# Opening and fill of a two-layer attention kernel on eight cores: load order, placement banks, spectral chain and products of ones

## The edit

- Loads: the second part of w_in0 goes from ScalarE's queue, where it waited for the first part, to SyncE's, ahead of the second half of x. Six 128x128 tables with the centring folded in on the host replace three. The expert weights (4 MB) are issued behind the spectral inputs without waiting for the first maxima, and the small weights behind them.
- Placements: three banks in place of four (the first bank used is 2), spread by a table PLACED_AHEAD over the fill's steps; the q product of the second half goes to bank 3, its low part is computed by GpSimd from a full-precision copy that ScalarE makes.
- The spectral chain: two products of 256 columns and one copy in the fill, three products in the loop's step 1 and one copy; the four steps in the loop's blocks 0 to 3 go, and the norm of the router matrix goes from block 4 to block 0. The values' products and their copy go ahead of the row of maxima.
- Products of ones: those behind the first nine go from the opening and the fill, with keep_streaming altogether.
- The store of the maxima waits for the placement of its own group. The loop's first three scores wait for the last three placements' copies.

```diff
@@ -58,12 +58,13 @@
 W_END = W_GROUP + G
 PLACED = 4 * G
 WARM = 9
+PLACED_AHEAD = ((), (), (3,), (4, 5), (), (6,), (7, 8), (9,), (10, 11), (12,), (), (13,), (14,))
 P_RING = 6
 AHEAD = 12
 NU = H * KB
 JOBS = H
 OW = S // 4
-STAGE = max(2 * G * S + G * KB * 32 + 7 * P,
+STAGE = max(2 * G * S + G * KB * 32 + 10 * P,
             NQ * HP * (QN + KN2) // 2 + (QN + KN2) + NQ * PARTS * (QN + KN2) // 2 + NQ * KN + NT * 8 * 32)
 NS = 2 * NQ
 MAX_ROW = len(PART_PAIRS)
...
@@ -275,7 +278,10 @@
             return n // 3, n % 3 == 0, n % 3 // 2
 
         def placed_bank(n):
-            return bank(n % 4)
+            return bank((n + 2) % 3)
+
+        def q_bank(f):
+            return bank((4, 3)[f])
 
         def placed(n):
 
...
@@ -343,28 +349,25 @@
         @block.sync
         def _(sp):
             sp.dma_start(w0[:, 0:W_FIRST], w_in0[:, 0:W_FIRST]).then_inc(ld_w0, 16)
-            for f in range(NQ):
-                sp.dma_start(x0T[:, f * QN:(f + 1) * QN], x_t[:, f * QN:(f + 1) * QN]).then_inc(ld_x[f], 16)
-            for dst, src in ((cos_sb, c_cos), (sin_sb, c_sin), (nsin_sb, c_nsin), (wre_sb, w_re), (wim_sb, w_im),
-                             (cm[:, 0:P], centre), (ident_sb[:], ident)):
+            sp.dma_start(x0T[:, 0:QN], x_t[:, 0:QN]).then_inc(ld_x[0], 16)
+            sp.dma_start(w0[:, W_FIRST:], w_in0[:, W_FIRST:]).then_inc(ld_more, 16)
+            sp.dma_start(x0T[:, QN:S], x_t[:, QN:S]).then_inc(ld_x[1], 16)
+            for dst, src in ((tables_sb, tables), (wre_sb, w_re), (wim_sb, w_im), (cm[:, 0:P], centre),
+                             (ident_sb[:], ident)):
                 sp.dma_start(dst, src).then_inc(ld_dft, 16)
-
+            for n in range(4):
+                at = slice(n * 4 * WC, (n + 1) * 4 * WC)
+                sp.dma_start(w_raw[:, at], w_exp[:, at]).then_inc(ld_we[n], 16)
             for dst, src in ((sim_sb, sim), (wo_sb, wo), (wout_sb, w_out), (rank_sb, rank), (w1, w_qkv)):
                 sp.dma_start(dst[:], src).then_inc(ld_small, 16)
             sp.dma_start(bias_sb[:], bias.unsqueeze(0).broadcast_to([P, D])).then_inc(ld_small, 16)
             sp.dma_start(gate_sb[:], gates.unsqueeze(0).broadcast_to([P, E])).then_inc(ld_small, 16)
-            sp.wait_ge(max0_ps, 1)
-            for n in range(4):
-                at = slice(n * 4 * WC, (n + 1) * 4 * WC)
-                sp.dma_start(w_raw[:, at], w_exp[:, at]).then_inc(ld_we[n], 16)
 
             def store_max(j):
                 a, g, b = job(j)
                 sp.wait_ge(mrow0_set, j + 1)
-                if j == 0:
-                    sp.wait_ge(placed_act, placed(3 * G - 1))
-                elif j == KB:
-                    sp.wait_ge(placed_act, placed(PLACED - 1))
+                if b == 0:
+                    sp.wait_ge(placed_act, placed(3 * G + g if a else 3 * g))
                 row, at = 2 * b * STRIP + MAX0, g * S + a * QN
                 dst = q0[row:row + 3 * MAX_STEP + 1:MAX_STEP, at:at + QN].bitcast(F32)
                 sp.dma_start(dst.rearrange("r (i n) -> r i n", n=P),
...
@@ -431,13 +434,17 @@
                 pool.tensor_scalar(place[:, g * BLOCKS:(g + 1) * BLOCKS], w0[:, W_PLACE:W_MORE],
                                    w0[:, W_GROUP + g:W_GROUP + g + 1], None, ALU.mult).then_inc(place_rest, 1)
 
-            pool.wait_ge(ld_small, 7 * 16)
-            pool.tensor_tensor(sim_sq[:], sim_sb[:], sim_sb[:], ALU.mult).then_inc(sim_sq_set, 1)
-            pool.memset(wk[:], 0.0).then_inc(wk_set, 1)
-            pool.wait_ge(wk_set, 1)
-            for strip in range(2):
-                at = slice(strip * HALF, (strip + 1) * HALF)
-                pool.tensor_copy(wk[:, strip, at], w1[:, D + strip * HALF:D + (strip + 1) * HALF]).then_inc(wk_set, 1)
+            pool.wait_ge(q_plain_set, 1)
+            pool.tensor_tensor(q_lo[:, QN:S], q_plain, q_hi[:, QN:S].bitcast(F32), ALU.subtract).then_inc(q_lo_rest, 1)
+
+            def small_weights():
+                pool.wait_ge(ld_small, 7 * 16)
+                pool.tensor_tensor(sim_sq[:], sim_sb[:], sim_sb[:], ALU.mult).then_inc(sim_sq_set, 1)
+                pool.memset(wk[:], 0.0).then_inc(wk_set, 1)
+                pool.wait_ge(wk_set, 1)
+                for strip in range(2):
+                    at = slice(strip * HALF, (strip + 1) * HALF)
+                    pool.tensor_copy(wk[:, strip, at], w1[:, D + strip * HALF:D + (strip + 1) * HALF]).then_inc(wk_set, 1)
 
             def parts_of(n):
                 at = slice(n * WC, (n + 1) * WC)
...
@@ -468,7 +475,9 @@
                 for n in (2 * (j - 2), 2 * (j - 2) + 1):
                     if 0 <= n < NWC:
                         parts_of(n)
-                if j == 10:
+                if j == 0:
+                    small_weights()
+                elif j == 10:
                     sim_lengths()
 
 
...
@@ -564,7 +573,7 @@
         def _(pe):
 
             def q_product(f):
-                pe.matmul(bank((4, 6)[f]), w0[:, 0:P], x0T[:, f * QN:(f + 1) * QN], start=True, stop=True).then_inc(
+                pe.matmul(q_bank(f), w0[:, 0:P], x0T[:, f * QN:(f + 1) * QN], start=True, stop=True).then_inc(
                     proj_ps, 1)
 
             def k_product(f):
...
@@ -576,10 +585,12 @@
 
             def place_rows(n):
                 g, queries, a = placement(n)
-                if n == 5:
+                if n == 4:
                     pe.wait_ge(placed_dve, 1)
-                elif n >= 4:
-                    pe.wait_ge(placed_act, placed(n - 4))
+                elif n >= 3:
+                    pe.wait_ge(placed_act, placed(n - 3))
+                if n == 3 * G:
+                    pe.wait_ge(q_lo_rest, 1)
                 if g and n < 3 * G:
                     pe.wait_ge(place_rest, g)
                 dst, at, first = placed_bank(n), slice(a * QN, (a + 1) * QN), g * BLOCKS
...
@@ -592,7 +603,7 @@
 
             def values0(quarter):
                 if quarter == 0:
-                    pe.wait_ge(mrow0_set, 1)
+                    pe.wait_ge(dft_a_sb, 1)
                 for t in range(2 * quarter, 2 * quarter + 2):
                     mm = pe.matmul(o_bank()[:, t * 32:(t + 1) * 32], x0T[:, t * P:(t + 1) * P],
                                    w0[:, W_FIRST:W_FIRST + G * DH], start=True, stop=True)
...
@@ -602,31 +613,22 @@
             def free_columns():
                 return o_bank()[:, OW + P:OW + 2 * P]
 
-            def dft_real():
-                pe.wait_ge(ld_dft, 7 * 16)
-                pe.matmul(free_columns(), wre_sb, cos_sb, start=False, stop=False, skip_group_check=True)
-                pe.matmul(free_columns(), wim_sb, sin_sb, start=False, stop=True, skip_group_check=True).then_inc(dft_a, 1)
-
-            def dft_imaginary():
-                pe.wait_ge(dft_a_sb, 1)
-                pe.matmul(free_columns(), wim_sb, cos_sb, start=False, stop=False, skip_group_check=True)
-                pe.matmul(free_columns(), wre_sb, nsin_sb, start=False, stop=True, skip_group_check=True).then_inc(dft_a, 1)
+            def dft_first():
+                pe.wait_ge(ld_dft, 5 * 16)
+                pe.wait_ge(q_plain_set, 1)
+                pe.matmul(o_bank()[:, OW:OW + 2 * P], wre_sb, tables_sb[:, 0:2 * P], start=True, stop=False)
+                pe.matmul(o_bank()[:, OW:OW + 2 * P], wim_sb, tables_sb[:, 2 * P:4 * P], start=False, stop=True).then_inc(
+                    dft_a, 1)
 
             def dft_second():
-                pe.wait_ge(dft_a_sb, 2)
-                pe.matmul(free_columns(), a_re, cos_sb, start=False, stop=False, skip_group_check=True)
-                pe.matmul(free_columns(), a_im, nsin_sb, start=False, stop=False, skip_group_check=True)
-                pe.matmul(free_columns(), ident_sb[:], ident_sb[:], start=False, stop=True,
-                          skip_group_check=True).then_inc(dft_m, 1)
-
-            def dft_third():
-                pe.wait_ge(dft_m_sb, 1)
-                pe.matmul(free_columns(), cm[:, 0:P], m_sb[:], start=False, stop=True, skip_group_check=True).then_inc(dft_c, 1)
+                pe.wait_ge(mrow0_set, 1)
+                pe.matmul(free_columns(), a_re, cos_sb, start=True, stop=False)
+                pe.matmul(free_columns(), a_im, nsin_sb, start=False, stop=False)
+                pe.matmul(free_columns(), cm[:, 0:P], ident_sb[:], start=False, stop=True).then_inc(dft_c, 1)
 
             def sim_norms():
                 pe.wait_ge(sim_sq_set, 1)
                 pe.wait_ge(const_set, 4)
-                pe.wait_ge(dft_c_sb, 1)
                 pe.matmul(free_columns()[:, 0:E], ones[:], sim_sq[:], start=False, stop=True,
                           skip_group_check=True).then_inc(sim_ss, 1)
 
...
@@ -658,7 +660,7 @@
 
             def max_T(j):
                 if j == 0:
-                    pe.wait_ge(placed_act, placed(PLACED - 1))
+                    pe.wait_ge(v0_sb, 1)
                 pe.wait_ge(mx_parts_set, j + 1)
```

(150 more changed lines are left out.)

## What the kernel has to compute

```python
x = L0_attn_x
x = _layernorm(x + _L0_attn_ref(x, L0_attn_Wq, L0_attn_Wk, L0_attn_Wv, L0_attn_Wo), axis=-1)
x = _layernorm(x + _L0_ffn_ref(x, L0_ffn_w_freq_real, L0_ffn_w_freq_imag, L0_ffn_bias), axis=-1)
x = _layernorm(x + _L1_attn_ref(x, L1_attn_W_qkv, L1_attn_W_out), axis=-1)
x = _layernorm(x + _L1_ffn_ref(x, ...), axis=-1)   # routed experts, 16 of them

# _L0_attn_ref: 16 heads of 8, 4 key/value heads, a position bias per head
attn = jnp.einsum('bhqd,bhkd->bhqk', q, k) * scale
attn = attn + slopes[None, :, None, None] * rel[None, None, :, :]
attn = jax.nn.softmax(attn, axis=-1)
out = jnp.einsum('bhqk,bhkd->bhqd', attn, v)
return out.transpose(0, 2, 1, 3).reshape(b, s, H * HD) @ Wo

# _L0_ffn_ref: a product in the frequency domain
x_freq = jnp.fft.fft(x, axis=-1)
y_freq = jnp.einsum('bnd,do->bno', x_freq, w)
return jnp.real(jnp.fft.ifft(y_freq, axis=-1)) + bias
```

## Baseline

| | |
|---|---|
| time, median of 3 runs | 339.99 us (339.11 to 340.41) |
| the profiled execution's own time | 340.19 us |
| its span, slowest core | 337.4 us, mean granted clock 0.976 |
| busy over the span: PE, DVE, ACT, POOL | 93%, 77%, 63%, 32% |
| DVE reductions of the first stage (L1383) | 128, 1221 ns each, 151.4 us busy |
| ACT exponentials of the first stage (L1215) | 256, 599 ns each, 137.4 us busy |
| products of ones: L765 in the whole kernel | 108 records, 19.1 us |
| between 100 and 120 us: PE, DVE, ACT busy | 19.42, 19.70, 18.59 us |
| first exponential | 30.20 us |

### One profiled run, no edit

How to read it: one execution, slowest core, us unless ns; L and a number is a source line. 1 busy time by engine, 2 the same in 40 slices (tenths; PEclk the granted TensorE clock), 3 DMA queues, 4 the chain that set the end, 5 groups by cost and what they waited for, 6 DMA issues and landing times.

```text
span 337.0 us, 7232 instructions; the slowest of 8 cores (333.8 to 337.4 us)
## 1 busy us (share of the span) xinstructions
PE 313.0 (93%) x2852; PEld 193.6 (57%) x2852; DVE 260.9 (77%) x440; ACT 211.1 (63%) x450; POOL 106.4 (32%) x164
## 2 busy tenths in 40 slices
PE   8999999999999999999999987999889999999790
PEld 6545434333333333333344464796679989999580
DVE  1896989899999999999971066597479698667755
ACT  2664888898989999999987524305433535453341
POOL 2500042244433334000000036400042789567113
PEclk9999999999999999999999999799999989898997
DMA  6692000000000000000000240870000000000000
GB/s 163 172 269 105 3 2 2 2 3 3 4 1 3 3 1 3 1 3 3 4 0 3 53 74 16 198 163 8 4 2 1 0 3 0 3 1 2 0 0 16
DMA packets 7862, 10.93 MB, mean 32 GB/s; under 512 B 1555, under 2 KB 6803, under 8 KB 7318
## 3 DMA queue, kind: packets, MB, share of 16 engines
q1 hardware_dynamic: 7296, 9.20, 11.0%
q0 software_dynamic: 384, 1.05, 1.2%
q10 hardware_dynamic: 150, 0.23, 0.2%
HBM read 7.01 MB, written 0.13 MB: 21 GB/s over the span
## 4 chain that ended last, share of the span: by engine, by line
PE 76%; DVE 12%; ACT 7%; issue 2%; POOL 1%; DMA 1%; POOLq 0%; SPq 0%; DVEq 0%
PE ps_lo L698 20%; PE ps_lo L676 16%; ACT probs L1215 4%; PE ps_lo L765 4%; PE ps_hi L655 4%; PE ps_hi L1007 3%; PE ps_hi L1009 3%; PE ps_hi L1008 3%; PE ps_lo L1007 2%; PE ps_lo L1009 2%; PE ps_lo L1008 2%; DVE tok L1614 2%; PE ps_lo L768 1%; PE ps_lo L663 1%; PE ps_hi L887 1%
## 5 line engine op out<-in xcount | busy, mean ns | idle before, releaser
L1383 DVE TENSOR_REDUCE mx<-ps_hi 128x2 f32<-128x1024 f32 x128 | 151.4, 1221 | 8.3 <-PE ps_hi L655 6.7
L1215 ACT ACTIVATE probs<-ps_lo 128x512 f32<-128x512 f32 x256 | 137.4, 599 | 19.4 <-PE ps_lo L676 17.8
L698 PE MATMUL ps_lo<-probs,v_all 128*32 128x256 f32 x1024 | 81.6, 390 | 4.3 <-ACT heads L1127 2.5
L676 PE MATMUL ps_lo<-q,k 32*128 32x512 f32 x256 | 72.8, 495 | 0.0
L655 PE MATMUL ps_hi<-k,q 32*128 32x512 f32 x256 | 61.9, 470 | 0.3 <-DVE mx L1383 0.2
L676 PEld LDWEIGHTS ps_lo<-q,k 32*128 32x128 f32 x256 | 31.5, 181 | 50.4 <-ACT probs L1215 25.7
L698 PEld LDWEIGHTS ps_lo<-probs,v_all 128*32 128x32 f32 x1024 | 21.1, 107 | 40.4 <-ACT probs L1215 35.8
L464 POOL TENSOR_SCALAR mx_parts<-mx_whole 128x8 fp32r<-128x8 f32 x16 | 3.7, 233 | 118.8 <-DVE mx_whole L1390 72.4
L535 POOL TENSOR_TENSOR tok_side<-tok_side,y_scaled 128x256 f32<-128x256 f32 (+1 forms) x36 | 28.3, 814 | 10.5 <-ACT y_scaled L1312 10.4
L1614 DVE SCALAR_TENSOR_TENSOR tok<-ps_hi,w_rt,tok 128x256 f32<-128x256 f32 (+1 forms) x52 | 24.0, 510 | 8.7 <-PE ps_hi L1009 8.1
L655 PEld LDWEIGHTS ps_hi<-k,q 32*128 32x128 f32 x256 | 24.6, 182 | 4.7 <-DVE mx L1383 2.0
(11 more groups left out here) (312 smaller groups left out, 463.5 us busy)
## 6 DMA issues: line engine op xcount, KB each, us to landing
w_raw<-w_exp SPq DMA_DIRECT2D x4, 1024.0 KB, 11.0
q_rep<-qk_p SPq DMA_DIRECT2D x12, 128.0 KB, 3.5
k_rep<-qk_p POOLq DMA_DIRECT2D x8, 128.0 KB, 3.5
x0T<-x_t SPq DMA_DIRECT2D x2, 256.0 KB, 4.2
q_rep<-seg_rows SPq DMA_DIRECT2D x2, 256.0 KB, 4.7
k_rep<-seg_rows SPq DMA_DIRECT2D x2, 256.0 KB, 5.4
k_rep<-qk_p SPq DMA_DIRECT2D x4, 128.0 KB, 3.7
q<-mrow SPq DMA_DIRECT2D x16, 8.0 KB
```

The lines of the kernel that those rows point to most:

```text
L676: pe.matmul(score0_bank(n, s), k0[rows, k_at:k_at + P], q0[rows, q_at:q_at + QN], start=True, stop=True, tile_position=(first, 0)).then_in ...
L698: mm = pe.matmul(o_bank()[32 * r:32 * r + 32, 0:OW], v_all[:, at:at + 32], probs[:, n % P_RING, r * OW:(r + 1) * OW], start=(kb == 0), sto ...
L1215: act.activation(probs[:, n % P_RING, a * QN:(a + 1) * QN], score0_bank(n, a), ACT.Exp).then_inc(s0_free, 1)
L1383: dve.reduce_max(mx0[:, j % 2, c, :, i], max0_banks(m).rearrange("p (h n) -> p h n", h=2), AX_X).then_inc(max0_done, 1)
```

## Expected

The prediction took VectorE's reductions over the score maxima to set the first attention stage's pace; 1.3 + 2.2 + 2.0 us less 0.5 us gave 5.0 us, so 335.0 us, between 332.0 and 338.6 us.

## On the chip

The kernel now needs 1.4% more time.

The changed kernel takes 345.49 us (342.59 to 346.53, 4 runs), the kernel before 340.12 us on the same chip: ratio 1.0142, interval 1.0101 to 1.0184. It is slower by 1.4%. A program on eight cores also has a slower state, in which the cores of one die show a lower clock whatever the kernel; where single cores fall as they do here, the time alone can't tell the two apart, so the traces of the cores are read beside it.

What follows compares the result with a forecast made beforehand.

Steps and rivals of the forecast that it cites:

- the price of the missing ones: First stage's fill: without products of ones TensorE's clock falls to 1.2 GHz, about 342 us; chance of slower 0.05.
- the sum: Whole kernel: 1.3 + 2.2 + 2.0 = 5.5 us gained, less 0.5 us, so 5.0 us and 335.0 us.
- The start of the reductions: VectorE ahead of the first stage's reductions: first one near 12 instead of 13.32 us, about 1.3 us sooner.
- The gaps between the reductions: VectorE's 7.1 us of waits for maxima in the first stage: 2.2 and 2.0 us go, 0.5 us back.
- the fill with the loop's opening: Waits before and as the loop opens: of gaps of about 2.9 us some 2.2 us go.
- the four spectral steps: Steps leaving the first stage's loop: about 0.5 us each, 2.0 us gained.
- the wider spectral product: Spectral product and copy now in the fill: cost 0.5 us, taken off the gain.
- The first exponential: ScalarE at the loop's opening: expert weights issued earlier, so the loop opens some 3.5 us sooner.

## Review

### Why the prediction was wrong

**The main cause.** The change took ten products of ones out, and six of them, between 23 and 33 us, were what kept TensorE's granted clock at its upper level. Without them it falls to 0.50 (1.2 instead of 2.4 GHz) on some of the cores at 25 to 30 us and stays there for 13 to 21 us, while the loop opens. With the six put back alone the changed kernel took 336.9 us against 339.5 us of the kernel before; with only the four of the opening put back 348.4 us (344.6 to 350.0); and with all ten taken out of the kernel before, and nothing else changed, 343.9 us against 339.1 us. The changed kernel took 345.5 us against 340.1 us.

**The step that failed: the price of the missing ones.** The prediction named this way to a slower kernel, the clock at 1.2 GHz in the fill and 342 us, but gave it a chance of 0.05 and left it out of the sum. The chance was far too small, and the size was too small for the slowest core. Its ground for the small chance was not stated, and the trace before had one against it: between 25 and 30 us TensorE was busy for 5.00 of 5.00 us, and in the chain of work that ended last 1.89 of the 2.65 us from 23.71 us on were products of ones (L768):

```profile
23.71 1.05 PE ps_lo L768 x2
24.77 0.43 PE ps_hi L655 x2
25.20 0.32 PE ps_lo L663 x2
25.52 0.84 PE ps_lo L768 x2
```

A good part of that stretch was the very products that were to go. Once they were taken out of the kernel before, TensorE was busy for 3.84 instead of 4.77 us between 20 and 25 us, just ahead of the fall. As to the size, 342 us is 7 us above the prediction's own 335. In the trace after, four of eight cores fell: their first stages ended at 193.1, 194.6, 195.5 and 200.1 us, against 187.9 to 189.0 us on the four that didn't, so a core that fell lost 4.7 to 11.7 us against their mean of 188.4 us. The 7 us were about right for a core in the middle, but the time goes by the slowest, which fell twice and lost 11.7 us.

**The time is the slowest of eight cores.** A fall on one core is enough. In each of the four executions at least one core had a span over 335 us (three, three, four and one of the eight), and the slowest had 340.6 to 344.5 us at a mean clock of 0.926 to 0.946, while the fastest cores were at 328.4 to 329.9 us with 0.986 to 0.994. In the profiled executions the average core had gained (334.2 against 336.1 us of span); the kernel had not.

**The start of the reductions: right in kind, smaller on most cores.** 1.3 us were forecast. On core 0 they began at 11.73 instead of 13.32 us, 1.6 us sooner, as the second part of the weights cost VectorE a wait of 2.59 instead of 5.02 us and the second low part went to GpSimd. Over the seven cores whose opening ran at the upper level the gain was 0.15 to 1.6 us, 0.95 us in the mean. What was missed is that the second half of x, now behind those weights, lets TensorE wait 0.4 to 1.8 us on seven of the eight cores. The core with 1.80 us fell to the lower clock at once and began at 16.60 us. Swapping the two loads didn't help (347.3 us): the wait for x came back on other cores.

**The gaps between the reductions: right in the sum, wrong in its parts.** Forecast were 2.2 us less for the fill with the loop's opening and 2.0 us less for the four spectral steps, with 0.5 us back for the wider spectral product. On core 0 the waits for maxima fell from 7.1 to 3.0 us, by 4.1 us. Up to 6 us behind the first exponential they fell only from 3.2 to 2.3 us, and one wait of 1.24 us is left where the loop opens; behind that they fell from 3.8 to 0.7 us, as the four steps had cost VectorE waits of 0.58, 0.77, 0.81 and 0.33 us (at 38.86, 49.41, 60.34 and 70.41 us), 2.5 us together. So a term that was too large and one that was too small made up for each other, and the good sum is in part luck. The first exponential came 2.5 us sooner (27.73 against 30.20 us), not 3.5 us. On the four undisturbed cores the first stage ended 5.0 to 6.5 us sooner, 5.7 us in the mean, where the sum said 5.0 us.

**Is the gain there once the clock is held?** Only a part. With all ten ones put back every core ended the first stage at 191.4 to 192.9 us, 192.35 us in the mean: 1.8 us ahead of the kernel before (194.18 us in the mean of its cores), 3.9 us behind the undisturbed cores of the changed kernel (188.45 us). The kernel took 336.8 us against 339.1 us. In the new fill placements stand between the maxima up to the loop, and with the ones among them VectorE waits 6.0 instead of 3.0 us for maxima (core 0). So the sum's 5 us counted a path that was short only because it had dropped what kept the clock up.

**What stood ahead of the falls.** The granted clock takes two values in these stretches, 1.00 and 0.50. The fall in the opening of the changed kernel had a wait of 1.80 us for a transfer ahead of it. Its falls at 25 to 30 us had none: no idle time is listed, and on the first core to fall TensorE was called busy for 4.96 of the 5.00 us before. In the kernel before without its ones TensorE did wait ahead of the fall (1.2 us for VectorE between 22 and 25 us), and all eight cores fell. The Trainium skill, page "TensorE: Matmul & The Clock Gate", section "What's actually happening", says that the throttled state is the default and that activity releases it; the trace agrees with its two levels, but being called busy was not enough here. In the section "HAM oscillation — how this bites in real kernels" of that page the Trainium skill tells of falls behind waits for transfers; the fall in the opening is of this kind, with a wait of 1.80 us, and the ones at 25 to 30 us are not, so there the measurement decides. Nearer is its section "A second HAM failure mode: psum-queue depth-cycling", which blames frequent micro-idles between groups of products; the runs here don't show whether it is the short gaps or the kind of products that counted.

**What stays open.** Why one of two cores falls and the other doesn't, with the same instructions at the same microsecond; whether fewer or smaller products of ones would do, and at which of the six places; whether the same thing makes the clock fall in the two kernels, with waits ahead in one and none in the other; and how much of the 5.7 us the earlier load of the expert weights brought by itself. None of these was tried.

### What to carry to other kernels

Products of ones look like ballast, and the busy share doesn't tell whether they can go. It contains them, and it can stay high without them: the changed kernel's TensorE was called busy for 4.96 of 5.00 us, and its clock fell on half of the cores. Before taking them out, price the lower clock by the rows and put it into the sum, not aside. With several cores, read each core's span and clock: a fall that hits one core in eight sets the time (342.6 us in the execution with one slow core). Take such a change in two steps, the shorter path with the ones kept first (here 0.6% faster), then the ones one at a time.

### What the runs showed of the hardware

- The granted clock fell to 0.50 with TensorE called busy for 4.96 of the 5.00 us before and no wait in its rows (core 7 of the changed kernel). It stayed at 0.50 for 13 to 21 us on the four cores of that kernel, while TensorE was called busy for 5.00 of 5.00 us (30 to 45 us on core 7). With the four ones of the opening put back two cores stayed down for 34 us, and with the loads swapped one did for 48 us, from 24 to 72 us. On every core it came back to 1.00 within the loop, while the loop's steps went on repeating.
- Idle times in the opening of 1.54, 1.55 and 1.80 us each had a fall to 0.50 behind them, on one core in each of three kernels without ones in the opening; idle times of 1.1 to 1.4 us on other cores had none. With products of ones put back behind them, waits of 1.6, 1.9 and 2.2 us had none either.
- The record of the granted clock can be wrong: one core was called 1.00 from 5 to 15 us while its pair of 512-column products for k took 1.91 us, against 1.02 us for the same pair on core 0 of the changed kernel. The length of a known product is the surer sign.
